# One 128-byte tile of the experts block declared earlier in SBUF

### Which function is being tuned?

```python
x = x + tanh(g_xattn[0]) * retention(_layernorm(x), ctx, ctx, Wh, wg_w, wo_w, gamma, beta)
x = x + tanh(g_ffn[0])   * bit_ffn(_layernorm(x), w1, w2, gamma)
x = x + tanh(g_xattn[1]) * hyena(ctx, ctx, _layernorm(x), ssm_kernel, D, 8)
x = x + tanh(g_ffn[1])   * experts(_layernorm(x), Wg, bg, Wgate, ..., Ws_down, bs_down)
```

```python
kv = jnp.einsum('bhil,bhjl->bijhl', k_, v_)
y = irfft(rfft(kv, n=fft_size) * rfft(ssm_kernel, n=fft_size), n=fft_size)[..., :L]   # causal convolution
out = y + kv * D[None, None, None, :, None]
out = jnp.einsum('bijhl,bhil->bjhl', out, q_)
```

### What does the change do?

The declaration of `skip` goes from the end of the block's SBUF tiles to the place right behind `zp`. Nothing else is edited. `P` is 128, `NCH * CHD` is 32, so the tile takes 128 bytes on each partition.

```diff
@@ experts_block @@
     t_raw, t_hi, t_lo = rest[:, 0], sb("t_hi", [P, D], F32R), sb("t_lo", [P, D], F32R)
     ZW, ZROW = 160, 20
     zp = sb("zp", [P, B, ZW])
+    skip = sb("skip", [P, NCH * CHD])
     x3T = sb("x3T", [P, KT, CH])
 
     xnat = sb("xnat", [P, TJ, D])
...
     pstats, pmv = sb("pstats", [P, TJ, 6]), sb("pmv", [P, TJ, 2])
     pve, prstd, pshift = (sb(n, [P, TJ]) for n in "pve prstd pshift".split())
     gb = sb("gb", [P, KT])
-    skip = sb("skip", [P, NCH * CHD])
```

### What did one profiled run look like?

How to read it: one execution, slowest core, us unless ns; L and a number is a source line. 1 busy time by engine, 2 the same in 40 slices (tenths; PEclk the granted TensorE clock), 3 DMA queues, 4 the chain that set the end, 5 groups by cost and what they waited for, 6 DMA issues and landing times.

```text
span 2029.5 us, 27663 instructions
## 1 busy us (share of the span) xinstructions
PE 1920.4 (95%) x10020; PEld 1565.7 (77%) x10050; DVE 1484.9 (73%) x2229; ACT 1027.9 (51%) x1468; POOL 1037.0 (51%) x788
## 2 busy tenths in 40 slices
PE   6999769999997669999999999999999999999998
PEld 5888746666653658888888888888888888888886
DVE  5877569888884777867876976876886787687422
ACT  4447547776764435336337427335434633733532
POOL 1110144444430856665666665666565566576554
PEclk9999889999999779999999999999999999999999
DMA  5866415566645113324244233242332423421422
GB/s 196 312 239 230 180 47 136 145 164 172 148 112 131 62 33 129 95 84 147 72 120 131 73 119 107 96 126 79 130 105 87 142 70 112 146 78 63 135 99 68
DMA packets 170115, 249.72 MB, mean 123 GB/s; under 512 B 91356, under 2 KB 92764, under 8 KB 163708
## 3 DMA queue, kind: packets, MB, share of 16 engines
q1 hardware_dynamic: 169692, 247.86, 39.7%
q10 hardware_dynamic: 288, 0.10, 0.0%
HBM read 193.13 MB, written 33.69 MB: 112 GB/s over the span
## 4 chain that ended last, share of the span: by engine, by line
PE 61%; POOL 2%; DVE 1%; issue 1%; DMA 1%; SPq 0%; DVEq 0%; ACT 0%; POOLq 0%; ACTq 0%
PE e_ps_u L54 6%; PE e_ps_out L54 6%; PE e_ps_u L55 6%; PE e_ps_u L56 6%; PE e_ps_out L56 6%; PE e_ps_out L55 6%; PE e_ps_g L55 4%; PE e_ps_g L56 4%; PE e_ps_g L54 4%; PE e_ps_m L56 4%; PE e_ps_m L55 4%; PE e_ps_m L54 4%; PE e_ps_m L2873 1%; DMA e_dn_raw<-in_md 1%; PE e_ps_m L2827 1%
## 5 line engine op out<-in xcount | busy, mean ns | idle before, releaser
L1418 POOL TENSOR_TENSOR e_gu_lo<-e_gu_raw,e_gu_hi 128x1024 fp32r<-128x1024 f32 (+1 forms) x128 | 287.8, 2251 | 176.0 <-ACT e_gu_hi L1722 175.5
L2277 DVE TENSOR_REDUCE e_x3T<-e_zp 128x128 f32<-128x1024 f32 x124 | 256.6, 2070 | 6.4 <-ACT x_held L1837 5.3
L1423 POOL TENSOR_TENSOR e_dn_lo<-e_dn_raw,e_dn_hi 128x512 fp32r<-128x512 f32 x128 | 183.8, 1438 | 110.2 <-ACT e_dn_hi L1728 109.4
L54 PE MATMUL e_ps_u<-e_xn_hi,e_gu_hi 128*128 128x512 f32 x512 | 203.3, 397 | 0.0
L54 PE MATMUL e_ps_out<-e_hd_hi,e_dn_hi 128*128 128x512 f32 x512 | 201.8, 394 | 0.0
L55 PE MATMUL e_ps_u<-e_xn_lo,e_gu_hi 128*128 128x512 f32 x512 | 199.9, 390 | 0.0
L56 PE MATMUL e_ps_u<-e_xn_hi,e_gu_lo 128*128 128x512 f32 x512 | 199.8, 390 | 0.0
L56 PE MATMUL e_ps_out<-e_hd_hi,e_dn_lo 128*128 128x512 f32 x512 | 199.6, 390 | 0.0
L55 PE MATMUL e_ps_out<-e_hd_lo,e_dn_hi 128*128 128x512 f32 x512 | 199.5, 390 | 0.0
L2209 DVE TENSOR_TENSOR e_hd_lo<-gate_held,e_hd_hi 128x512 fp32r<-128x512 f32 x128 | 146.6, 1145 | 70.2 <-ACT e_hd_hi L1752 70.0
L1439 POOL TENSOR_TENSOR e_kv_raw<-e_ke 128x512 f32<-128x512 f32 x128 | 148.2, 1158 | 82.5 <-DVE e_kv_lo L2241 76.9
(11 more groups left out here) (316 smaller groups left out, 5070.3 us busy)
## 6 DMA issues: line engine op xcount, KB each, us to landing
e_gu_raw<-in_mgu SPq DMA_DIRECT2D x96, 512.0 KB, 3.8
e_dn_raw<-in_md SPq DMA_DIRECT2D x128, 256.0 KB, 2.8
e_wb<-wts SPq DMA_DIRECT2D x8, 1536.0 KB, 7.2
c<-in_ctxT SPq DMA_DIRECT2D x8, 1024.0 KB, 7.7
raw_w<-in_w1T SPq DMA_DIRECT2D x8, 1024.0 KB, 4.9
x_held<-in_w2T SPq DMA_DIRECT2D x8, 1024.0 KB, 7.4
gates<-gate_held SPq DMA_DIRECT2D x8, 1024.0 KB, 5.6
vals<-o SPq DMA_DIRECT2D x8, 1024.0 KB, 4.9
```

The lines of the kernel that those rows point to most:

```text
L54: nc.tensor.matmul(out, w_hi, x_hi, start=first, stop=False, skip_group_check=skip)
L1418: nc.gpsimd.tensor_tensor(gu_lo[:, s % 2, a], gu_raw[:, s % 2, a], f32(gu_hi[:, s % 2, a]), ALU.subtract).then_inc(gulo_done, 1)
L1423: nc.gpsimd.tensor_tensor(dn_lo[:, s % 2], dn_raw[:, s % 2], f32(dn_hi[:, s % 2]), ALU.subtract).then_inc(dnlo_done, 1)
L2277: nc.vector.tensor_reduce(x3T[:, lb].rearrange("p (b n) -> p b n", b=B)[:, :, hh * CD:(hh + 1) * CD], zv(5, (1, 8), (21, 8)), AX.X, ALU.ad ...
```

### How fast was the old version?

| | |
|---|---|
| median of 3 runs | 2030.34 us (2029.69 to 2031.29) |
| profiled execution, its own time | 2031.29 us |
| its span in the profile | 2029.5 us, 27663 instructions |
| mean granted TensorE clock | 0.975 |
| busy: PE, VectorE, GpSimd, ScalarE | 1920.4, 1484.9, 1037.0, 1027.9 us |
| chain that ended last | PE 61%, POOL 2%, DVE 1%, DMA 1% |

### What was predicted before the run?

The prediction took TensorE to bound the experts block and added 0 us for the change to 2030.3 us, as no instruction is added or removed and no address effect was assumed. It forecast 2030.3 us, range 2025 to 2036 us.

### What happened to the run time?

The edit cost 0.95% of the run time.

The changed kernel takes 2049.44 us (2048.5 to 2049.96, 4 runs) against 2030.01 us (2027.44 to 2031.29, 4 runs): slower, ratio 1.0095 with a 95% interval from 1.0081 to 1.0109. That is 19.4 us.

A forecast was written before the change was run, and what follows sets the result against it.

The forecast's parts named there:

- TensorE sets the time in this block: Experts block, 1000 to 1800 us: TensorE busy for practically all of 800 us, VectorE for 613 us.
- the first-order sum: Whole kernel: instructions, order, semaphores and transfers stay the same, so the forecast was 2030.3 + 0 us.
- No address effect can be read out of the rows: Matmuls of 512 fp32r columns: 390 to 397 ns on tiles that move and on one that stays.
- VectorE's operations on moved tiles would be hidden by slack: VectorE, such as the reduction into x3T: a quarter of the stretch is slack, hiding a few per cent.
- The strongest way to a slower end: 4224 matmuls reading shifted xn and hd, 8 ns longer each: 34 us more, 2064 us; slower by over 0.2%: chance 0.15.

### Why was the prediction wrong?

The main cause: the change put the tiles that stream through TensorE (`xn`, `hd`) 128 bytes out of step with the weight tiles (`gu`, `dn`), counted within 256 bytes. Each of the 4224 matmuls of 512 columns in the experts block then starts 4.86 ns later after the one before it (232.43 ns against 227.57 ns). That is 20.5 us against a measured loss of 19.4 us. With the streamed tiles 256 bytes later instead of 128 the kernel took 2029.36 us, and with weights and streamed tiles moved by 128 together 2028.26 us, both as before (2029.38 us). With the weights alone out of step it took 2048.45 us.

- TensorE sets the time in this block. Right. It was busy for practically all of the 800 us from 1000 us on in both kernels (799.1 and 800.0 us), at a granted clock of 1.00. This is why 2% per matmul came through to the end undiminished.
- The change adds no instruction and no wait, so the first-order sum is zero. The first half is right, with 27663 instructions in both and the same order on every engine. The sum is wrong: it counted instructions and took the length of each as given.
- No address effect can be read out of the rows, so the cost of the address was put at nothing. This is the step that failed; the runs showed 4.86 ns for each of 4224 matmuls in its place. The step compared matmuls on tiles that would move (397 ns on `xn_hi`, 390 ns on `hd_lo`) with those on one that would not (397 ns on `wg_hi`) and took the absolute start of a tile for what matters. But in the kernel before all of these pairs stand at a distance of a multiple of 256 bytes, so such rows could not show the effect. The 397 ns were means as well, raised by single long instances (40 of 512 on `xn_hi` and 4 of 128 on `wg_hi` took over 430 ns); the median of all three groups was 389 ns. The comparison of a median of 389 with a least of 387 ns says only that the stream was steady at one distance.
- The trace of the kernel before did hold a pair that differs. The convolution units run the same weights (`t`) against the first and then the second half of a slot of the `kv` tile; the second starts 8 x 36 x 4 = 1152 bytes later, 128 within 256. The timeline of the kernel before has for one unit of 24 matmuls:

```profile
1202.69 0.29 PE L54 MATMUL e_ps_m<-e_kv_hi,e_t_hi 128*128 128x288 f32 x1
...
1204.27 0.29 PE L54 MATMUL e_ps_m<-e_kv_hi,e_t_hi 128*128 128x288 f32 x1
...
1205.87 0.40 PE L54 MATMUL e_ps_out<-e_hd_hi,e_dn_hi 128*128 128x512 f32 x1
```

  The first 12 take 1.58 us, the other 12 take 1.60 us. Over the whole trace the spacing is 131.26 ns in first halves and 133.35 ns in second halves, 1.6% more. Group means hide it, since both halves carry the same name and shape. It agrees with the cause. The two halves also write different columns of PSUM, and no run was made to move these tiles against each other. But ahead of the first group of rows some units take their weights from the `hd` tile, and with `hd` alone moved by 128 bytes the order of these turned round, from 131.6 and 133.3 ns to 133.2 and 131.9 ns, though they write where they wrote before.
- VectorE's operations on moved tiles would be hidden by slack. Right: the median of the reduction into `x3T` went from 2075 to 2090 ns, and after 760 us TensorE's waits for other engines are 0.9 us before and none after.
- The strongest way to a slower end was 4224 matmuls on shifted tiles, each 8 ns longer, to 2064 us. The matmuls and their count were right, and so was that an address makes them longer; but it is the distance to the weights that does it, as shifting all tiles alike cost nothing. The price was too high, 8 ns for what measured 4.86; it was a mean raised by long instances (397 ns) less the usual 389 ns, a difference that has nothing to do with an address. Slower by over 0.2% was given a chance of 0.15, and the range ended at 2036 us.

The Trainium skill, on its page "TensorE: Matmul & The Clock Gate", section "Step-by-step: what each phase is for", says that TensorE reads SBUF through two independent ports, one for the streamed operand and one for the weight load. The runs here limit what may be taken from that: the spacing moves between 227.57 and 232.45 ns with nothing but the distance between the two tiles, so two ports do not make the placing of the tiles free. The same page's section "Back-to-back issue gap" gives N / 2.4 + 2.5 ns for the isolated gap of a matmul of N columns, which is 216 ns at 512, an estimate from that page, and about 131 ns at 512 columns for a sustained stream of pairs of weight load and matmul. These traces agree with neither: they have 227 to 232 ns, with fp32r operands and a weight load beside each matmul.

What stays open is why the distance matters. That nothing outside TensorE is needed is shown: in the last 3.2 us of TensorE's work, with the other compute engines idle and a DMA share of 0.00, the spacing was 227 ns before and 232 ns after. That a set of weights out of step costs while it is loaded and again while it is used is shown too: with only the lo weights out of step two of three spacings were slow, 232.4 and 233.6 ns beside 228.3 ns, and the kernel took 2043.9 us, where one slow spacing in three would have given 2036.3 us. The second of these is slow although the weights loaded beside it are in step with the streamed tile, so a clash of the streamed tile with the load beside it cannot be the whole of it. A shared bank of memory with a period of 256 bytes would fit the period, but no run shows it. Other distances than 0, 64 and 128 bytes (within 256), other types than fp32r and loads of other sizes than 128 columns were not tried.

### What carries over to other kernels?

Where TensorE is full and, as here, fp32r weights are loaded beside every matmul, the SBUF start of the weight tile and of the streamed tile belong together: keep their distance a multiple of 256 bytes, and put tiles of odd size (here a 128-byte one) behind all operands of matmuls or pad them. Judge such a change by the spacing of matmul starts and by medians of a steady stretch, not by group means, and count a few ns per matmul times all matmuls before calling a change of layout free. Only fp32r matmuls with 128-column weights were run here. When asking whether a cost exists, check that the rows compared differ in the thing in question.

### What did the runs show of the hardware?

- The time of a stream of fp32r matmuls, each with its own weight load, depends on the distance between the two SBUF tiles: 227.57 ns per matmul of 512 columns at 0 bytes within 256, 229.47 ns at 64, 232.4 ns at 128.
- A shift of both tiles alike did not matter: both 128 bytes later gave 227.53 ns.
- The weight loads themselves keep their median of 188 ns at a distance of 0 and of 128 bytes; only where hi and lo weights differ in their offset did the median of one of three go to 192 ns.
